# A graph layer with a recurrent tail: the adjacency built from one run of 128 edges per 4 destinations

### Which function is being tuned?

```python
src, dst = src[argsort(dst)], dst[argsort(dst)]        # in setup_inputs: edges sorted by destination
def _edge_conv(x, src, dst, W, b):
    xi = x[dst]
    xj = x[src]
    m = jnp.concatenate([xi, xj - xi], axis=-1) @ W + b
    s = jax.ops.segment_sum(m, dst, num_segments=N)
    cnt = jax.ops.segment_sum(jnp.ones((dst.shape[0],), m.dtype), dst, num_segments=N)
    return s / jnp.maximum(cnt, 1.0)[:, None]
# gnn: three layers h = relu(_edge_conv(h)), then concatenate([x, h1, h2, h3]) @ Wf + bf
xn = _layernorm(x)
x = x + gnn(xn, edges) + linear_attention(xn)
x = x + recurrence(_layernorm(x))                      # gates i, c, o over 2500 steps
return x
```

### What was edited?

A group is now 4 destinations, and it has one run of 128 edges that starts at a multiple of 32. The edges are loaded as overlapping rows of 128 (11 to a partition), their fields are made by integer operations on all of them, and matrix products pick for each of the 630 groups its run: one column a group. VectorE writes each picked value twice, as a pair. The loop then compares whole batches of 18 groups with an iota, TensorE makes one product a group, and ScalarE stores six groups at a time. The adjacency has 2520 columns in place of 2560, so the last of five chunks has 472. The first layer's weights no longer wait for the edge fields.

```diff
-    G, CAP = 32, 6
-    UG = 4
-    NG = UG * (-(-N // (UG * G)))
-    BA = 3
+    G, GR = 4, 32
+    UG, SU = 6, 3
+    BG = UG * SU
+    NG = BG * (-(-N // (BG * G)))
+    NU = NG // UG
     ND = NG * G
-    COMB = NT * G
+    US = NT * G
-    EB = -(-ET // P)
+    ER = (E - P) // GR + 2
+    EB = -(-ER // P)
+    NGP = -(-NG // 64) * 64
+    HG = NGP // 2
...
-        onehot_u = build(2 * CAP * COMB // 2).bitcast(FP16).rearrange("p (b k n) -> p b k n", b=2, k=CAP)
+        onehot_u = build(2 * BG * US // 2).bitcast(FP16).rearrange("p (b g n) -> p b g n", b=2, g=BG)
+        onehot_a = build(2 * BG * P // 2).bitcast(FP16).rearrange("p (b g n) -> p b g n", b=2, g=BG)
...
+        pair_u = sb("pair_u", [P, NGP, 2], FP16)
+        pair_a = sb("pair_a", [P, NGP, 2], FP16)
...
-        FT = 13
+        ST, FT = 8, 12
...
-                sp.dma_start(raw_[:, 0:full_b, :], e[0:full_b * P * P].rearrange("(b p e) -> p b e", p=P, e=P)) \
+                sp.dma_start(raw_[:, 0:EB - 1, :], bass.AP(e.tensor, e.offset, [[GR, P], [GR * P, EB - 1], [1, P]])) \
                     .then_inc(S["edges_loaded"], 16)
...
             for l in range(LAYERS + 1):
-                if l == 0:
-                    sp.wait_ge(S["fields_tr"], 9)
...
-            with pool.Fori(0, NG // UG) as j:
-                for b in range(UG):
-                    g = j * UG + b
-                    start = pool.value_load(starts[0:1, ds(g, 1)], min_val=0, max_val=ET - 1)
...
-                    nc.gpsimd.tensor_copy(window[:, b], table[:, :, ds(start, CAP)]) \
-                        .then_inc(S["window_set"], 1)
...
-            for g in range(2):
-                distances(g, g)
-                from_distances(g, g)
-            with act.Fori(0, NG // UG - 1) as j:
-                for b in range(UG):
-                    store(j * UG + b, b, True)
-            for b in range(UG):
-                store(NG - UG + b, b, b + 2 < UG)
+            for n in range(NU):
+                act.wait_ge(S["counts_done"], n + 1)
+                nc.scalar.copy(AT[:, :, n * UG * G:(n + 1) * UG * G].rearrange("p s (g d) -> p s g d", d=G),
+                               ps[n % 4][:, 0:UG * US].rearrange("p (g s d) -> p s g d", g=UG, s=NT)) \
+                    .then_inc(S["counts_stored"], 1)
...
+            def rows_below():
+
                 dve.wait_ge(S["edges_loaded"], 96)
+                nc.vector.tensor_copy(first[:, :], draw[:, :, 0]).then_inc(S["first_ready"], 1)
                 dve.wait_ge(S["first_ready"], 1)
+                dve.wait_ge(S["iota_ready"], 12)
                 for b in range(EB):
+                    nc.vector.tensor_scalar(less[:, b, :], begin[:, :], first[:, b:b + 1], None, ALU.is_gt) \
                         .then_inc(S["less_done"], 1)
+            def source_fields():
+
+                nc.vector.tensor_scalar(f_i, sraw, log_p, log_g, ALU.arith_shift_right, ALU.arith_shift_left) \
+                    .then_inc(S["edge_fields"], 1)
+                nc.vector.tensor_scalar(f_j, draw, G - 1, None, ALU.bitwise_and).then_inc(S["edge_fields"], 1)
+                dve.wait_ge(S["edge_fields"], 2)
+                nc.vector.tensor_tensor(f_i, f_i, f_j, ALU.bitwise_or).then_inc(S["edge_fields"], 1)
+                dve.wait_ge(S["edge_fields"], 3)
+                nc.vector.tensor_copy(edge_u, f_i).then_inc(S["edge_fields"], 1)
+
+            def other_fields():
+                nc.vector.tensor_scalar(sraw, sraw, P - 1, None, ALU.bitwise_and).then_inc(S["edge_fields"], 1)
+                nc.vector.tensor_scalar(draw, draw, log_g, None, ALU.arith_shift_right).then_inc(S["edge_fields"], 1)
+                dve.wait_ge(S["edge_fields"], 6)
+                nc.vector.tensor_copy(edge_a, sraw).then_inc(S["edge_fields"], 1)
+                nc.vector.tensor_copy(edge_g, draw).then_inc(S["edge_fields"], 1)
+
+            def start_rows():
                 dve.wait_ge(S["starts_sum"], 1)
+                for h in range(2):
+                    nc.vector.tensor_scalar(start[:, h * HG:(h + 1) * HG], ps[h][:, 0:HG], -1.0, 0.0,
+                                            ALU.add, ALU.max).then_inc(S["start_ready"], 1)
+                dve.wait_ge(S["start_ready"], 2)
+                for b in range(EB):
+                    nc.vector.tensor_scalar(less[:, b, :], start[:, :], row_no[:, b:b + 1], None, ALU.is_equal) \
+                        .then_inc(S["row_hot"], 1)
+
+            def window_pairs():
...
+                    nc.vector.tensor_copy(pair_u[:, g_, :], ps[h][:, 0:HG].unsqueeze(2).to_broadcast([P, HG, 2])) \
+                        .then_inc(S["pair_ready"], 1)
...
+                if t == 6:
+                    rows_below()
+                if t == 7:
+                    source_fields()
                 if t == 8:
-                    pair_field()
-                if t == 10:
-                    source_and_group_fields()
-                if t == 11:
-                    starts_below()
-                if t == FT + 2:
-                    starts_and_table()
+                    other_fields()
+                if t == ST + 2:
+                    start_rows()
+                if t == FT + 4:
+                    window_pairs()
...
-                    for k in range(CAP):
-                        ins = nc.vector.tensor_scalar(onehot_u[:, b % 2, k, :], iota_u[:, :],
-                                                      window[:, b, 0, k:k + 1], None, ALU.is_equal)
-                    ins.then_inc(S["ohu_ready"], 1)
+            def halves(ap, count):
+                return ap.rearrange("p (n o) -> p n o", o=2).unsqueeze(1).to_broadcast([P, BG, count, 2])
+
+            dve.wait_ge(S["pair_ready"], 4)
+            for n in range(NG // BG):
+                if n >= 2:
+                    dve.wait_ge(S["counts_done"], (n - 1) * SU)
+                g_ = slice(n * BG, (n + 1) * BG)
+                for hot, iota, pair, w in ((onehot_u, iota_u, pair_u, US), (onehot_a, iota_a, pair_a, P)):
+                    nc.vector.tensor_tensor(hot[:, n % 2].rearrange("p g (n o) -> p g n o", o=2),
+                                            halves(iota[:, :], w // 2),
+                                            pair[:, g_, :].unsqueeze(2).to_broadcast([P, BG, w // 2, 2]),
+                                            ALU.is_equal).then_inc(S["hot_ready"], 1)
...
+                if t == ST:
+
+                    pe.wait_ge(S["less_done"], EB)
+                    for h in range(2):
+                        for b in range(EB):
+                            ins = nc.tensor.matmul(ps[h][:, 0:HG], ones_h[:, :], less[:, b, h * HG:(h + 1) * HG],
+                                                   start=(b == 0), stop=(b == EB - 1))
+                    ins.then_inc(S["starts_sum"], 1)
                 if t == FT:
...
+                    pe.wait_ge(S["row_hot"], EB)
+                    pe.wait_ge(S["edge_fields"], 8)
+                    for bank, f in ((0, edge_u), (4, edge_a), (6, edge_g)):
+                        for h in range(2):
+                            for b in range(EB):
+                                ins = nc.tensor.matmul(ps[bank + h][:, 0:HG], f[:, b, :],
+                                                       less[:, b, h * HG:(h + 1) * HG],
+                                                       start=(b == 0), stop=(b == EB - 1))
+                        ins.then_inc(S["fields_done"], 1)
...
-                    for k in range(CAP):
-                        lhs = onehot_a[:, b, k, :] if k < BA else onehot_d[:, b % 2, k - BA, :]
-                        for h in range(2):
-                            ins = nc.tensor.matmul(ps[2 * (b % 2) + h][:, 0:CB], lhs,
-                                                   onehot_u[:, b % 2, k, h * CB:(h + 1) * CB],
-                                                   start=(k == 0), stop=(k == CAP - 1))
-                    ins.then_inc(S["counts_done"], 1)
+            for n in range(NU):
+                if n % SU == 0:
+                    pe.wait_ge(S["hot_ready"], 2 * (n // SU + 1))
+                if n >= 4:
+                    pe.wait_ge(S["counts_stored"], n - 3)
+                for i in range(UG):
+                    g = n % SU * UG + i
+                    ins = nc.tensor.matmul(ps[n % 4][:, i * US:(i + 1) * US], onehot_a[:, n // SU % 2, g, :],
+                                           onehot_u[:, n // SU % 2, g, :], start=True, stop=True)
+                ins.then_inc(S["counts_done"], 1)
```

More of the change, by code:

```diff
@@ L49, in graph_layer_kernel @@
     LAYERS = 3
-    G, CAP = 32, 6
-    UG = 4
-    NG = UG * (-(-N // (UG * G)))
-    BA = 3
+    G, GR = 4, 32
[3 more added lines that the diff above has]
+    NU = NG // UG
     ND = NG * G
-    COMB = NT * G
-    CB = COMB // 2
+    US = NT * G
     ET = -(-E // P)
-    EB = -(-ET // P)
     EL = E - (ET - 1) * P
-    ETP = ET + CAP + 1
+    ER = (E - P) // GR + 2
+    EB = -(-ER // P)
+    NGP = -(-NG // 64) * 64
+    HG = NGP // 2
     CW = 512
```

(173 more changed lines are left out.)

12 lines of the change are left out of this document (removed).

### What does the profiler show before the change?

One profiled execution on the slowest core, in us unless ns is written; L12 is line 12 of the kernel. 1 busy time (PEld: TensorE's weight loads), 2 busy tenths in 40 slices (PEclk: granted clock), 3 DMA queues, 4 the chain that ended last, 5 costly groups with the idle time before them and its releaser, 6 DMA issues.

```text
span 1598.5 us, 38781 instructions
## 1 busy us (share of the span) xinstructions
PE 1425.4 (89%) x13438; PEld 1032.1 (65%) x13438; DVE 893.9 (56%) x3041; ACT 573.1 (36%) x2036; POOL 158.3 (10%) x359
## 2 busy tenths in 40 slices
PE   5888866666799999999998999999999999999997
PEld 2465334433344444444456699999999999999995
DVE  5576888888463322241243366666655555555555
ACT  2343377777200110020004744444433333333331
POOL 0030166666100000000000000000000000000000
PEclk9889999999999999999999955555565666656665
DMA  3100000000000000000001000000000000000001
GB/s 106 40 1 1 14 0 0 0 0 0 1 1 1 7 7 0 0 1 0 0 0 40 1 0 0 0 1 0 0 1 2 0 0 0 0 1 0 0 0 66
DMA packets 12727, 11.63 MB, mean 7 GB/s; under 512 B 2148, under 2 KB 12420, under 8 KB 12676
## 3 DMA queue, kind: packets, MB, share of 16 engines
q1 hardware_dynamic: 12676, 10.97, 2.2%
HBM read 8.41 MB, written 2.56 MB: 7 GB/s over the span
## 4 chain that ended last, share of the span: by engine, by line
PE 63%; DVE 14%; POOL 8%; issue 7%; ACT 6%; POOLq 3%; DMA 0%; DVEq 0%; ACTq 0%
PE bank L1376 16%; PE bank L1320 15%; PE bank L1388 12%; PE bank L1141 9%; POOL work L453 4%; DVE Yp L1069 3%; PE bank L1364 3%; PE bank L1340 3%; ACT Yp L651 2%; POOL work L449 2%; POOLq L444 2%; ACT Yp L642 2%; PE bank L1264 1%; PE bank L1218 1%; DVE Yp L1075 1%
## 5 line engine op out<-in xcount | busy, mean ns | idle before, releaser
L1376 PE MATMUL bank<-AT,ident 128*128 (+1 forms) x1878 | 437.4, 399 | 1.2 <-DVE AT L1049 1.2
L1376 PEld LDWEIGHTS bank<-AT,ident 128*128 128x128 f32 x1878 | 387.8, 300 | 1.7 <-DVE AT L1049 1.7
L1388 PE MATMUL bank<-Yp,rz 128*128 128x32 f16 x5952 | 296.2, 189 | 26.1 <-DVE Yp L1075 19.0
L1388 PEld LDWEIGHTS bank<-Yp,rz 128*128 128x128 f16 x5952 | 278.9, 107 | 44.8 <-DVE Yp L1075 29.7
L1320 PE MATMUL bank<-AT,Yp 128*128 (+1 forms) x1200 | 261.5, 379 | 7.5 <-issue 3.6
L1320 PEld LDWEIGHTS bank<-AT,Yp 128*128 (+1 forms) x1200 | 117.1, 98 | 153.6 <-issue 15.6
L1069 DVE TENSOR_TENSOR_SCAN Yp<-Yp 128x128 f32<-128x128 f32 x312 | 132.6, 425 | 142.9 <-ACT Yp L645 133.1
L642 ACT ACTIVATE Yp<-bank 128x64 f32<-128x64 f32 x312 | 71.4, 229 | 313.7 <-PE bank L1388 313.7
L1388 PE MATMUL bank<-Yp,Wd 128*128 128x32 f16 x2208 | 175.4, 186 | 0.0
L1388 PEld LDWEIGHTS bank<-Yp,Wd 128*128 128x128 f16 x2208 | 150.2, 105 | 0.0
L921 DVE TENSOR_SCALAR rz<-iota_u,work 128x640 f16<-128x640 f16 x480 | 148.8, 380 | 0.0
(11 more groups left out here) (194 smaller groups left out, 1541.4 us busy)
## 6 DMA issues: line engine op xcount, KB each, us to landing
out<-X SPq DMA_DIRECT2D x4, 512.0 KB
X<-in_x SPq DMA_DIRECT2D x3, 640.0 KB, 6.0
Wcat<-in_L_gnn_Wf SPq DMA_DIRECT2D x4, 256.0 KB, 3.1
AT<-in_L_mix_Wqkv SPq DMA_DIRECT2D x1, 768.0 KB, 8.4
Wcat<-in_L_gnn_W SPq DMA_DIRECT2D x3, 256.0 KB, 2.8
Wd<-in_L_gnn_W SPq DMA_DIRECT2D x3, 256.0 KB, 4.2
X<-in_x SPq DMA_DIRECT2D x1, 512.0 KB, 8.4
out<-X SPq DMA_DIRECT2D x1, 384.0 KB
```

The lines of the kernel that those rows point to most:

```text
L1376: nc.tensor.matmul(ps[2 * g + u % 2][:, 0:GW], ident[:, :], row[:, g * GW:(g + 1) * GW], start=True, stop=False, skip_group_check=True)
L1388: ins = nc.tensor.matmul(bank[:, o:o + CH], w[:, k, col(b)], h[:, u % 2, k * CH:(k + 1) * CH], start=False, stop=last and k == KH - 1, ski ...
```

### How long did it take before?

| | before |
|---|---|
| median of three runs | 1600.81 us |
| the profiled execution: time | 1598.53 us |
| the profiled execution: span | 1598.5 us |
| TensorE (PE) busy | 1425.4 us (89%) |
| VectorE (DVE) busy | 893.9 us (56%) |
| ScalarE (ACT) busy | 573.1 us (36%) |
| GpSimd (POOL) busy | 158.3 us (10%) |
| adjacency, 195 to 413 us | 218 us |

### What was predicted before the run?

The prediction saw no engine full in the old adjacency loop, its groups passing engines in turn, and VectorE's comparisons setting the new loop, ScalarE close. Sum: 1600.8 - 136 + 15 - 5 = 1475 us, range 1456 to 1522.

### Did it help?

Run time went up by 3288.3%.

The kernel after took 54,200.65 us (median of four runs, 54,196.39 to 54,207.28) against 1599.67 us before: 33.883 times as long, 95% interval 33.835 to 33.931. The forecast was 1475 us.

What follows compares the result with a forecast made beforehand.

Steps and rivals of the forecast that it cites:

- a term that the sum put at nothing: Work behind the adjacency: the sum changed nothing there except 5 us off for the smaller last chunk.
- the loop that builds the adjacency: Adjacency loop between 195 and 413 us: about 82 us with filling and draining, 136 less.
- preparing the edges: Key-value stage: longer integer work on eleven rows a partition and 88 added matmuls, about 15 us more.
- a narrower last chunk of columns: Last chunk shrinks from 512 to 472 columns: 5 us off 15 equal chunks.
- a stall in the comparisons: Loop: re-reading one pair stalls comparisons to twice full price; loop 300 us, 1690 in all; slower given 0.04.
- half of about 1.1 ns an element: VectorE's loop comparisons: 16-bit operands ending in contiguous pairs cost half the full price, so the loop takes 75 us.
- 1546 were forecast for that case: Loop comparisons: if the pairs brought nothing, full price an element and about 1546 us in all.
- the estimate of 560 to 720 for runs of four: ScalarE in the loop: 105 copies of 480 elements at 0.56 to 0.72 us each, 59 to 76 us.

### Why was the prediction wrong?

**The main cause.** The change fills 82 unused rows of the table of destinations with zeros. A group's run of 128 edges is found by counting the rows that begin below the group, and a row of zeros counts for every group but the first, so the runs are picked 82 rows too far along. The total of the degrees then differs from E, the number of edges, and the kernel takes its general path, which gathers the edges 128 at a time: 53,150 of the 54,206 us lie between 310 and 53,460 us, in that path. With the unused rows filled with 4095 in place of 0, and nothing else altered, the kernel took 1462.77 us (0.915 of before, 0.9135 to 0.9166). With the zeros kept and 83 instead of 1 subtracted from the count of rows, it took 1461.97 us.

**The step that failed** is a term that the sum put at nothing. The prediction took the time before, changed three terms (136 us off for the loop that builds the adjacency, 15 more for preparing the edges, 5 off for a narrower last chunk of columns) and left all other work behind the adjacency as it was. That work took 1,185 us before, from the start of the degrees at 413.42 us to the end, and 53,923 us after, from 282.75 us to the end. Which path runs there is chosen by a value that the changed part computes, the total of the degrees. The prediction's one way to a slower end, a stall in the comparisons with 1690 us in all, was a matter of rates too; a flag that turns was not weighed. The count of rows that gives each group's run could have been followed, with the fill of the unused rows as its first case: the old fill, 1 << 20, kept those rows out of the count. Whether the old fill would do in the new kernel, which turns the fields of all rows into fp16, was not tried.

**The path alone has the price.** The kernel before, made to compare the total with E + 1 and so sent down the general path with no edge missed, took 54,603.78 us. With the rows filled with 4095 and the runs at multiples of 64, which miss under 1% of the edges, the time was 54,320.14 us. So within 1% the price doesn't depend on how many edges are missed.

**The terms, on the path that the sum assumed,** are shown by the kernel with 4095 in the unused rows; its 1462.77 us lie within the forecast range of 1456 to 1522. Its profiled execution ends at 1460.2 us and that of before at 1598.5, 138.3 us apart; the forecast difference was 126. The window of its loop, up to the degrees:

```profile
205.20:280.50 75.30, 47.81 (x631) 41.43 (x632) 73.05 (x70) 51.91 (x105) 0.00 (x0) 0.52 0.02 8
```

| term | forecast | measured |
|---|---|---|
| the loop, 218 us before | -136 | -143 (75.3 us to the degrees) |
| edge preparation | +15 | +10 (the loop begins at 205.2 us, not 195; between 203.0 and 207.5 in four executions) |
| last chunk of 472 columns | -5 | -3.8 (degrees and layers 433.3 us, not 437.0) |
| the rest, same work | 0 | -1.6 (746.5 us, not 748.1) |

The prediction took half of about 1.1 ns an element for VectorE's comparisons, because each value stands there twice, as a pair. That held: they grow by 0.52 ns an element with pairs and by 1.04 with the value read singly, and with single values the kernel took 1532.77 us where 1546 were forecast for that case. ScalarE's copies took 567 ns, at the lower end of the estimate of 560 to 720 for runs of four, and didn't delay the loop: VectorE was busy for 73.05 of its 75.3 us. The estimate supposed writes in runs of four; in the code the fours are on the side that is read, and 24 values in a row are written. Of the edge preparation, TensorE's waits of 0.95 and 3.21 us for VectorE could be avoided: with three steps of it placed three tiles earlier the kernel took 1458.05 us. Putting the destination group into the first field, which leaves out 22 of the 88 products that prepare the edges, took it to 1452.08 us (0.9085 of before, 0.9072 to 0.9099); how much of that the products give is not shown.

### What carries over to other kernels?

Where a kernel checks its own result and has a second path, ask first whether the change can alter what is checked; that is worth more than any term of the sum. Unused rows of a padded table take part in every count and comparison, so follow the padding value through each of them when the padding changes. When a time is out by a factor, look at the instruction count and at groups that had no rows before, not at the durations of the changed lines.

### What did the runs show of the hardware?

The granted clock of TensorE fell in the new loop. It was 0.99 in the loop before, with PE busy for 145 of 218 us, and 0.52 in the loop after, with PE busy for 46 of 73 us; 0.5 is the lower of its two levels, 1.2 GHz. In the loop no cost of it shows, since VectorE, busy for 73.03 of the 73.1 us, set the pace. Elsewhere the level differed between executions: 44 products of 320 columns took 9.00 us in the trace of the kernel after and 6.15 us in that with 4095 in the unused rows, each behind a wait of 3.21 us for VectorE; in the traces with single values and with the zeros' shift taken back they took 9.01 and 7.83 us. Windows over these products, first after, then with 4095:

```profile
61.90:70.90 9.00, 9.00 (x46) 5.58 (x47) 0.70 (x2) 0.00 (x0) 0.00 (x0) 0.68 0.00 0
```

```profile
60.00:66.00 6.00, 5.94 (x44) 4.32 (x45) 0.76 (x3) 0.00 (x0) 0.00 (x0) 1.00 0.00 0
```

The same instructions behind the same wait got a clock of 0.68 and of 1.00, and a gain of 3 us in a stage with such products can be the clock's.

ScalarE's copies of the counts read runs of four fp32 values and wrote rows of 24 fp16 values, with 5,040 bytes from one row to the next, at 1.18 ns an element: 567 ns for 480. In the kernel before, copies of 320 that were read in one piece and written in runs of 32 took 412 ns, 1.29 ns an element, and operations that wrote 320 single fp32 values apart from each other took 810 ns, 2.53 ns an element.
